# Rotary q without its second projection: the sine product's halves swapped on ScalarE, in a fused attention and mixture-of-experts kernel

## The chip, the cores and the metric

The kernel runs on one core of a Trainium2 chip. The metric is the device time of one execution in microseconds; lower is better. The core has TensorE (PE, which multiplies matrices and loads its weights through PEld), VectorE (DVE), ScalarE (ACT), GpSimd (POOL, which also issues the indirect DMAs) and SyncE (SP, which issues the plain DMAs). Each engine works through its own instruction list in order, and the lists are tied together by semaphores only.

## The reference

Inputs are 16 batches of 512 tokens of 128 features. First an attention block without a softmax, with 8 heads of 16 features:

```python
x = x + attn(layernorm(x))
# attn: q, k, v, gate = four 128x128 projections
q = q * cos + rotate_half(q) * sin
k = k * cos + rotate_half(k) * sin
num = einsum(q, einsum(k, v)) * scale + v.sum
den = einsum(q, k.sum) * scale + seq_len
o = (num / den + depthwise_conv5(v)) * gate
attn = o @ Wo.T
```

`rotate_half` takes the 16 features of a head, swaps their two halves of 8 and negates the half that comes to the front. Then a mixture of 8 experts, of which each token uses two: `x = x + ffn(layernorm(x))`.

## The kernel before

The kernel has two stages. In the attention stage every engine runs a function `step(i)` for i = -2 to 16, and each step works on several batches at once: batch i goes through its projections, batch i-1 through the attention product, batch i-2 leaves attention, batch i-3 is normed again and gets its gate values, and the rows of batch i-4 are scattered to the regions of their experts. In the expert stage 39 tiles of 512 rows run through the experts' two matmuls, and the results are gathered and added. The change lies in the attention stage alone; the expert stage starts when it ends.

The order inside a step is written out by hand, engine by engine, and it matters here:

- **PE** (`step`, L589): the v-sum product (L594) and K^T V of batch i-1 (L600); the q projection of batch i, which is three matmuls of 512 columns each, as high and low parts (`project`, L507); the same once more with the rows of Wq in swapped order, into the second half of `qp`; the ranks of batch i-4 (L532); the way out of attention for batch i-2 (L545); the first half of k and v; the attention product of batch i-1 (L627, L630), which overwrites `qp` and so waits until both q products of batch i have been read; the rest of k and v, the gate values, the gate projection, the transposes, and 15 matmuls of the convolution.
- **DVE** (`step`, L1175): masks K^T V (`kvbd`, L1184); `q_c` = q x cos (L1195); turns ranks into slots (`place`, L1122); the norm's shift `nb` (L1142); `q_s` = swapped q x sin (L1201); the residual; statistics; the division; `k_c`, `k_s`, with the halves of k swapped by reading; the output product `oT`; and then the routing of batch i-3 (`choose`, L1108): the largest values, `lg` = logits minus the largest (L1070), the indices of the largest, the one-hots, `pr`, `ohs`, and the weights.
- **ACT** (`step`, L796): norms, copies out of PSUM, and last the copy of the gate, `gT` (L831). In steps 0 to 4 it then rounds one or two experts' weights (`split_high`, L757), from which DVE makes the low parts at the end of its step (`split_low`, L1153).
- **POOL** (`step`, L920): `qrot` = `q_c` + `q_s` (L925), three scatters of rows, `ktok` = `k_c` + `k_s` (L931), five scatters (L916).

In steps 12 to 15 a small table is made as well, which names the first tiles of the expert stage. PE has three products for it (`early_table`, L565), which stand at the head of the step, ahead of K^T V. DVE reads each right after `kvbd` (`early_read`, L1283) and works the rest in between the routing.

## Time and profile before

| | us |
|---|---|
| median of 3 runs (518.46 to 521.24) | 520.4 |
| the profiled execution, its own time | 520.29 |
| span of its trace | 518.5 |

Busy shares of the span: PE 92%, PEld 76%, DVE 85%, POOL 62%, ACT 60%. The attention stage takes about the first 230 us of the span, and 12 of its steps, i = 4 to 15, run with everything in them. In these rows an instruction has its start, its length, its engine and line, what it writes and reads, and in brackets the idle time of its engine just before it and what ended that.

### The profile page before, as it was taken

What the parts mean: (1) busy time and instruction counts of PE and PEld (TensorE: products, weight loads), DVE (VectorE), ACT (ScalarE), POOL (GpSimd) and SP (SyncE); (2) the same over time, 40 slices, a digit from 0 to 9 for tenths busy, and PEclk for the clock granted to TensorE, in tenths of its full rate; (3) what the DMA queues carried; (4) which work ended last, traced back from release to release, by engine and by line L of the source; (5) the groups of instructions that cost most, each with busy time, mean ns of one, the idle gap of its engine ahead of it and who ended that gap; (6) DMA issues with size and microseconds to landing.
All of it is one profiled execution on the core that took longest, in us unless ns stands there. A gap on an engine that the chain in (4) does not pass through costs nothing. (4 is left out here: it accounts for less than half of the span.)

```text
span 518.5 us, 10044 instructions
## 1 busy us (share of the span) xinstructions
PE 476.3 (92%) x2680; PEld 393.7 (76%) x2680; DVE 440.2 (85%) x1427; ACT 312.8 (60%) x709; POOL 321.6 (62%) x303
## 2 busy tenths in 40 slices
PE   1999999999999989877898999999999989999993
PEld 1788878888888878766676778887888868778871
DVE  6779999999999998876786678888888979799995
ACT  3554544444444444246887677777777766767772
POOL 1221177777777776678166002888888887777773
PEclk9999999999999999997999799999999999999997
DMA  8835999978999811157279776999999999998965
GB/s 261 268 115 188 355 346 323 343 273 304 341 341 338 308 39 40 40 191 253 105 256 339 256 271 239 285 287 283 286 289 286 298 302 306 323 327 306 317 203 164
DMA packets 63816, 134.74 MB, mean 260 GB/s; under 512 B 8208, under 2 KB 22928, under 8 KB 58768
## 3 DMA queue, kind: packets, MB, share of 16 engines
q1 hardware_dynamic: 51984, 116.78, 63.4%
q0 software_dynamic: 11776, 17.32, 13.6%
q8 instruction: 22, 0.36, 0.3%
q14 instruction: 34, 0.28, 0.2%
HBM read 29.82 MB, written 63.09 MB: 179 GB/s over the span
## 5 line engine op out<-in xcount | busy, mean ns | idle before, releaser
L916 POOL DMA_INDIRECT rows_in<-yrow,slots x128 | 126.3, 987 | 48.0 <-issue 36.0
L1453 DVE TENSOR_TENSOR hl<-hf,hh 128x512 fp32r<-128x512 f32 x156 | 110.2, 707 | 9.9 <-ACT hh L879 4.8
L875 ACT ACTIVATE hf<-qp,wst 128x512 f32<-128x512 f32 x104 | 72.2, 694 | 39.8 <-PE qp L502 33.1
L1451 DVE CAST hh<-hf 128x512 fp32r<-128x512 f32 x144 | 66.4, 461 | 19.1 <-ACT hf L875 18.8
L959 POOL DMA_INDIRECT yrow<-rows_out,slots x40 | 42.4, 1060 | 50.2 <-DMA rows_out<-yo 37.9
L975 POOL DMA_INDIRECT xres<-rows_out,slots x32 | 50.7, 1585 | 9.8 <-issue 9.8
L925 POOL TENSOR_TENSOR qrot<-q_c,q_s 128x512 f32<-128x512 f32 x16 | 20.4, 1273 | 52.1 <-DVE q_s L1201 52.1
L762 ACT ACTIVATE yrow<-xres,nb,rs 128x128 f32<-128x128 f32 x64 | 26.4, 482 | 43.2 <-DVE nb L1142 43.2
L500 PE MATMUL qp<-xT_h,wst 128*128 128x512 f32 x104 | 46.1, 444 | 5.3 <-DMA wst<-wres 3.3
L875 ACT ACTIVATE hf<-kvp,wst 128x512 f32<-128x512 f32 x52 | 36.0, 692 | 20.9 <-PE kvp L502 17.1
L861 ACT ACTIVATE yo<-gate_wo,wv 128x128 f32<-128x128 f32 x156 | 44.2, 371 | 1.1 <-PE gate_wo L495 1.1
L502 PE MATMUL qp<-xT_l,wst 128*128 128x512 f32 x104 | 41.8, 402 | 0.0
L501 PE MATMUL qp<-xT_h,wst 128*128 128x512 f32 x104 | 41.5, 399 | 0.0
L969 POOL DMA_INDIRECT first_got<-rows_out,slots x32 | 32.8, 1024 | 9.8 <-issue 9.4
L500 PE MATMUL kvp<-hh,wst 128*128 128x512 f32 x80 | 32.8, 410 | 2.1 <-DVE hl L1453 1.8
L500 PE MATMUL conv<-xnT_h,wconv_h 128*128 128x512 f32 x80 | 32.8, 410 | 0.4
L500 PE MATMUL kv<-hh,wst 128*128 128x512 f32 x76 | 30.9, 406 | 2.4 <-DVE hl L1453 2.3
L501 PE MATMUL kvp<-hh,wst 128*128 128x512 f32 x80 | 31.8, 398 | 0.0
L502 PE MATMUL kvp<-hl,wst 128*128 128x512 f32 x80 | 31.8, 398 | 0.0
L501 PE MATMUL conv<-xnT_h,wconv_l 128*128 128x512 f32 x80 | 31.6, 395 | 0.0
L762 ACT ACTIVATE xn<-xres,nb,rs 128x128 f32<-128x128 f32 x64 | 26.4, 485 | 8.6 <-DVE nb L1142 8.6
L502 PE MATMUL conv<-xnT_l,wconv_h 128*128 128x512 f32 x80 | 31.5, 394 | 0.0
(223 smaller groups left out, 1348.6 us busy)
## 6 DMA issues: line engine op xcount, KB each, us to landing
wst<-wres SPq DMA_DIRECT2D x39, 1030.5 KB, 5.4
rows_out<-tail SPq DMA_DIRECT2D x28, 1280.0 KB
xg<-rows_in SPq DMA_DIRECT2D x39, 272.0 KB
rows_out<-yo SPq DMA_DIRECT2D x39, 256.0 KB, 3.0
wraw<-in_w_experts SPq DMA_DIRECT2D x8, 512.0 KB, 4.3
out_x<-xres SPq DMA_DIRECT2D x16, 256.0 KB
rows_in<-tail SPq DMA_DIRECT2D x11, 272.0 KB, 3.1
rows_in<-yrow,slots POOLq DMA_INDIRECT x128, 5.2
```

The costliest lines, as they stand in the source:

```text
L500: nc.tensor.matmul(dst, w_h, r_h, start=first, stop=False)
L501: nc.tensor.matmul(dst, w_l, r_h, start=False, stop=False)
L502: third = nc.tensor.matmul(dst, w_h, r_l, start=False, stop=last)
L762: last = nc.scalar.activation(dst[:, j, 0:D], xres[:, x_batch * SUB + j, :], ACT.Identity, bias=nb[o][:, at + j:at + j + 1], scale=rs[o][: ...
L861: last = nc.scalar.activation(yo[t % NBUF][:, j, :], TY[:, j * D:(j + 1) * D], ACT.Copy, scale=wv[t % NBUF][:, j:j + 1])
L875: nc.scalar.activation(hf[n % N_H][:], hbank(t, c), ACT.Silu, bias=b_part(wst[t % NBUF], c, 1)).then_inc(s["h_silu"], 1)
L916: nc.gpsimd.indirect_dma_start(rows_in, bass.IndirectOffsetOnAxis(ap=slots[:, f, k, j:j + 1], axis=0), rows_of(f)[:, j, :], None).then_inc ...
L959: nc.gpsimd.indirect_dma_start(got[b % N_GOT][:, j, :], None, rows_out, bass.IndirectOffsetOnAxis(ap=slots[:, b, 1, j:j + 1], axis=0)).the ...
L969: nc.gpsimd.indirect_dma_start(first_got[b % N_FIRST][:, j, :], None, rows_out, bass.IndirectOffsetOnAxis(ap=slots[:, b, 0, j:j + 1], axis ...
L975: nc.gpsimd.indirect_dma_start(xres[:, b * SUB + j, :], None, rows_out, bass.IndirectOffsetOnAxis(ap=slots[:, b, 0, j:j + 1], axis=0), com ...
L1451: nc.vector.tensor_copy(hh[n % N_H][:], hf[n % N_H][:]).then_inc(s["h_high"], 1)
L1453: nc.vector.tensor_tensor(hl[n % N_H][:], hf[n % N_H][:], hh[n % N_H][:].bitcast(F32), ALU.subtract).then_inc(s["h_low"], 1)
```

## The change

q and k are laid out by halves: the 64 features that stand in the first half of their head come first, then the other 64. The rows of Wq and Wk, the tables of sine and cosine and the head masks are put in that order ahead of the run. Then:

- PE makes one q projection, not two; the weights `w_proj` have four parts, not five.
- DVE multiplies the same q by a sine table that is rolled by half, and ACT copies the two halves of the product crosswise into a new tile `q_t`, at the end of its step behind `gT` and ahead of the expert weights.
- POOL adds `q_c` and `q_t`; this addition stands no longer at the head of POOL's step but behind `ktok` and two of the five scatters.
- `k_s` reads two blocks of 64 in place of 8 blocks of 8 for each token.
- DVE takes the indices of the largest values ahead of `lg`, not behind it.
- The small table's products move from the head of PE's step to behind `leave_attention`, and DVE's readings of them from behind `kvbd` to behind the residual.

```diff
-N_PROJ = 5
+N_PROJ = 4
+HALF = P // 2
...
+        q_t = sa("q_t", [P, S])
...
             def early_table(i):
                 if i == EARLY_AT:
+                    after(pe, "ks_masked", i)
                     after(pe, "rt", (EARLY_FROM - 1) * RT_STEPS + 9)
...
-                if i == EARLY_AT + 4:
-                    pe.wait_ge(s["table_e"], 2)
...
                     after(pe, "ktok_ready", c + 1)
                     after(pe, "ks_masked", c)
-                    early_table(i)
+                    early_wait(i)
                     for j in range(SUB):
...
                     project(qp[:, 0:512], 0, par, "q_psum")
-                    project(qp[:, 512:1024], 1, par, "qp_psum")
                 if on(i, 4):
                     rank(i - 4)
                 if on(i, 2):
                     leave_attention(i - 2)
+                early_table(i)
...
                     nc.scalar.copy(gT[par][:], GW[:]).then_inc(s["g_saved"], 1)
+                if on(i, 0):
+                    after(act, "q_sin", b + 1)
+                    after(act, "q_rot", b)
+                    nc.scalar.copy(q_t[0:HALF, :], q_s[HALF:P, :])
+                    nc.scalar.copy(q_t[HALF:P, :], q_s[0:HALF, :]).then_inc(s["q_turned"], 1)
                 for e in halved_in(i):
                     split_high(e)
...
-                if on(i, 0):
-                    after(pool, "q_sin", b + 1)
-                    after(pool, "num_psum", b - 1)
-                    nc.gpsimd.tensor_tensor(qrot[par][:], q_c[:], q_s[:], ALU.add).then_inc(s["q_rot"], 1)
...
                     nc.gpsimd.tensor_tensor(ktok[:], k_c[:], k_s[:], ALU.add).then_inc(s["ktok_ready"], 1)
                     if on(i, 4):
                         to_experts(f, 0, range(SUB - 1, SUB))
-                        to_experts(f, 1, range(SUB - 1))
+                        to_experts(f, 1, range(1))
+                    after(pool, "q_turned", b + 1)
+                    after(pool, "num_psum", b - 1)
+                    nc.gpsimd.tensor_tensor(qrot[par][:], q_c[:], q_t[:], ALU.add).then_inc(s["q_rot"], 1)
                     if on(i, 4):
-                        to_experts(f, 1, range(SUB - 1, SUB))
+                        to_experts(f, 1, range(1, SUB))
...
                 link(last, 5)
+                for j in range(n * SUB):
+                    last = nc.vector.max_index(top_at[:, j, :], top8[:, j, :], lgs[:, j, :])
+                link(last, 6)
                 after(dve, "ex_ready", b)
                 nc.vector.tensor_tensor(lg[:, w], lgs[:, w], top8[:, w, 0:1].to_broadcast([P, n * SUB, E]), ALU.subtract
                                         ).then_inc(s["lg_sub"], n)
-                for j in range(n * SUB):
-                    last = nc.vector.max_index(top_at[:, j, :], top8[:, j, :], lgs[:, j, :])
-                link(last, 6)
...
-                    early_read(i)
...
-                    after(dve, "qp_psum", b + 1)
-                    nc.vector.tensor_tensor(q_s[:], qp[:, 512:1024], sinT, ALU.mult).then_inc(s["q_sin"], 1)
+                    after(dve, "q_turned", b)
+                    nc.vector.tensor_tensor(q_s[:], qp[:, 0:512], sinT, ALU.mult).then_inc(s["q_sin"], 1)
...
                 if on(i, 2):
                     residual(d)
+                early_read(i)
...
                     def halves(v, t):
-                        return v.rearrange("p j (h t e) -> p j h t e", h=H, t=2)[:, :, :, t, :]
+                        return v[:, :, t * HALF:(t + 1) * HALF]
```

The new `early_wait(i)` holds the waits in steps 13 and 15 for DVE's reading of the table product in the step before.

## Rows read from the trace of the kernel before

**Rows 1.** Busy time of each engine in one step (i = 10), by stretches.

```profile
139.43:152.66 13.23, 13.03 (x90) 11.41 (x89) 12.48 (x59) 6.46 (x18) 10.28 (x10) 1.00 0.97 341
```

**Rows 2.** Timeline of PE in step 10: start, length, what, idle before.

```profile
139.43 0.39 PE L594 MATMUL kvp<-wproj_sb,xsum 128*128 128x128 f32 x2
...
141.25 0.39 PE L500 MATMUL qp<-xnT_h,wproj_h 128*128 128x512 f32 x1
...
141.94 0.19 PE L532 MATMUL rows<-oh,bef 128*128 128x32 bf16 x1
...
144.13 0.37 PE L627 MATMUL qp<-vrow,ends_r 128*128 128x272 f32 x1 [0.20 <-DVE q_s L1201]
...
152.66 0.38 PE L594 MATMUL kvp<-wproj_sb,xsum 128*128 128x128 f32 x2
```

**Rows 3.** Timeline of DVE from step 10 to the head of step 11.

```profile
140.81 0.29 DVE L1184 TENSOR_TENSOR kvbd<-kv,second_sb 128x128 f32<-128x128 f32 x1 [0.17 <-PE kv L600]
...
143.19 0.68 DVE L1201 TENSOR_TENSOR q_s<-qp,second_sb 128x512 f32<-128x512 f32 x1
...
149.38 0.89 DVE L1070 TENSOR_TENSOR lg<-lgs,top 128x32 f32<-128x32 f32 x1
...
152.89 0.26 DVE L1092 TENSOR_TENSOR ohs<-oh 128x32 f32<-128x32 f32 x1
...
154.03 0.29 DVE L1184 TENSOR_TENSOR kvbd<-kv,second_sb 128x128 f32<-128x128 f32 x1 [0.18 <-PE kv L600]
```

**Rows 4.** Waits from 60 to 230 us: total, times, longest.

```profile
PE qp L627 <- DVE q_s L1201: 4.5, 12, 1.3
```

**Rows 5.** Timeline of POOL in step 10.

```profile
143.96 1.27 POOL L925 TENSOR_TENSOR qrot<-q_c,q_s 128x512 f32<-128x512 f32 x1 [0.77 <-DVE q_s L1201]
...
148.92 1.29 POOL L931 TENSOR_TENSOR ktok<-k_c,k_s 128x512 f32<-128x512 f32 x1
```

**Rows 6.** Groups by line, POOL, step 10: busy, mean ns, idle before.

```profile
L916 POOL DMA_INDIRECT rows_in<-yrow,slots x8 | 7.7, 965 | 2.2 <-issue 2.2
```

**Rows 7.** One line's instructions: `lg`, lengths in ns, lowest, median, highest.

```profile
L1070 DVE TENSOR_TENSOR lg<-lgs,top x15: 173/899/1091, 55.5 to 245.9; 128x32 f32<-128x32 f32 x14, 128x64 f32<-128x64 f32 x1
```

**Rows 8.** Timelines of DVE and POOL in step 3, the shortest `lg`.

```profile
55.53 0.17 DVE L1070 TENSOR_TENSOR lg<-lgs,top 128x32 f32<-128x32 f32 x1
...
54.30 1.28 POOL L931 TENSOR_TENSOR ktok<-k_c,k_s 128x512 f32<-128x512 f32 x1 [3.23 <-DVE k_s L1241]
```

**Rows 9.** Timeline of ACT in step 10.

```profile
150.44 0.57 ACT L831 COPY gT<-gate_wo 128x512 f32<-128x512 f32 x1
```

**Rows 10.** Timelines of ACT, DVE and PE in steps 0 to 4.

```profile
31.40 2.01 ACT L757 CAST wres<-wraw 128x1024 fp32r<-128x1024 f32 x2
...
17.18 0.69 DVE L1236 TENSOR_TENSOR k_c<-kvp,tabk 128x512 f32<-128x512 f32 x1 [1.43 <-PE kvp L518]
...
32.49 2.36 DVE L1153 TENSOR_TENSOR wres<-wraw,wres 128x1024 fp32r<-128x1024 f32 x2 [0.33 <-ACT wres L757]
35.34 0.29 DVE L1184 TENSOR_TENSOR kvbd<-kv,second_sb 128x128 f32<-128x128 f32 x1 [0.48 <-PE kv L600]
...
36.80 0.68 DVE L1201 TENSOR_TENSOR q_s<-qp,second_sb 128x512 f32<-128x512 f32 x1
...
58.11 0.18 DVE L1088 TENSOR_TENSOR pr<-ex,red 128x32 f32<-128x32 f32 x1
...
60.39 0.28 DVE L1184 TENSOR_TENSOR kvbd<-kv,second_sb 128x128 f32<-128x128 f32 x1
...
38.13 0.29 PE L627 MATMUL qp<-vrow,ends_r 128*128 128x272 f32 x1
```

**Rows 11.** Timeline of DVE at the heads of steps 14 and 15.

```profile
195.78 0.29 DVE L1184 TENSOR_TENSOR kvbd<-kv,second_sb 128x128 f32<-128x128 f32 x1 [1.40 <-issue]
...
210.66 0.29 DVE L1184 TENSOR_TENSOR kvbd<-kv,second_sb 128x128 f32<-128x128 f32 x1 [1.18 <-PE kv L600]
```

**Rows 12.** Timeline of POOL at the end of the attention stage.

```profile
236.58 1.69 POOL L944 TENSOR_TENSOR rs<-ve,half 128x8 f32<-128x8 f32 x1
```

More of the change, by code:

```diff
@@ L271, in build @@
             st1_ready st2_ready mv1_ready mv2_ready ve_ready ln_log ln_rs nb_ready xn_ready xnT_psum xnTh_ready xnTl_ready
-            q_psum qp_psum q_sin q_rot kvp_psum k_sin ktok_ready vtok_ready conv_psum g_psum g_saved
+            q_psum q_sin q_turned q_rot kvp_psum k_sin ktok_ready vtok_ready conv_psum g_psum g_saved
             kv_psum vs_psum v_row v_low v_ends ks_masked num_psum rden_ready att_ready a_tr o_ready
@@ L515, in keys_values @@
                     dst = kvp[:, 2 * j * D:2 * (j + 1) * D]
-                    nc.tensor.matmul(dst, xnT_h[par][:, rows], wproj_h[:, 3:5, :], start=True, stop=False)
-                    nc.tensor.matmul(dst, xnT_h[par][:, rows], wproj_l[:, 3:5, :], start=False, stop=False)
-                    last = nc.tensor.matmul(dst, xnT_l[par][:, rows], wproj_h[:, 3:5, :], start=False, stop=True)
+                    nc.tensor.matmul(dst, xnT_h[par][:, rows], wproj_h[:, 2:4, :], start=True, stop=False)
+                    nc.tensor.matmul(dst, xnT_h[par][:, rows], wproj_l[:, 2:4, :], start=False, stop=False)
+                    last = nc.tensor.matmul(dst, xnT_l[par][:, rows], wproj_h[:, 2:4, :], start=False, stop=True)
                 return last
@@ L563, in _, with early_wait @@
             early = KV[:, 2 * D:2 * D + RE]
+            def early_wait(i):
+                if i in (EARLY_AT + 1, EARLY_AT + 3):
+                    pe.wait_ge(s["early_read"], (i - EARLY_AT + 1) // 2)
             def early_table(i):
                 if i == EARLY_AT:
+                    after(pe, "ks_masked", i)
                     after(pe, "rt", (EARLY_FROM - 1) * RT_STEPS + 9)
@@ L570, in early_table @@
                                      start=True, stop=True).then_inc(s["cum_psum_e"], 1)
-                if i == EARLY_AT + 1:
-                    pe.wait_ge(s["early_read"], 1)
                 if i == EARLY_AT + 2:
+                    after(pe, "ks_masked", i)
                     pe.wait_ge(s["touch_e"], 1)
@@ L576, in early_table @@
                 if i == EARLY_AT + 3:
-                    pe.wait_ge(s["early_read"], 2)
+                    after(pe, "ks_masked", i)
                     pe.wait_ge(s["pick_e"], 1)
@@ L593, in step @@
                     after(pe, "vtok_ready", c + 1)
-                    nc.tensor.matmul(kvp[:, 0:D], xsum[o][:].to_broadcast([P, P]), wproj[:, 4, :], start=True, stop=True).then_inc(s["vs_psum"], 1)
+                    nc.tensor.matmul(kvp[:, 0:D], xsum[o][:].to_broadcast([P, P]), wproj[:, 3, :], start=True, stop=True).then_inc(s["vs_psum"], 1)
                     after(pe, "ktok_ready", c + 1)
                     after(pe, "ks_masked", c)
-                    early_table(i)
+                    early_wait(i)
                     for j in range(SUB):
@@ L648, in step @@
                         after(pe, "x2_ready", i - 1)
-                    project(GW[:], 2, par, "g_psum")
+                    project(GW[:], 1, par, "g_psum")
                 if on(i, -1):
@@ L1165, in split_convolution @@
                 dve.wait_ge(s["late_in"], 16)
-                nc.vector.tensor_tensor(wconv[:], lrows, wproj[:, 4:5, :].to_broadcast([P, TAPS, D]),
+                nc.vector.tensor_tensor(wconv[:], lrows, wproj[:, 3:4, :].to_broadcast([P, TAPS, D]),
                                         ALU.mult).then_inc(s["wsplit"], 1)
@@ L1463 @@
 RT_STEPS = 11
+BY_HALF = np.arange(D).reshape(H, 2, DK // 2).transpose(1, 0, 2).reshape(-1)
 LAST_STEP = N_TILES + ADD_LAG + 4
@@ L1473, in rope_tables @@
     sign = np.where(np.arange(DK) < DK // 2, -1.0, 1.0).astype(np.float32)
-    cos = np.tile(np.cos(emb).astype(np.float32), (1, H))
-    sin = np.tile(np.sin(emb).astype(np.float32) * sign[None, :], (1, H))
+    cos = np.tile(np.cos(emb).astype(np.float32), (1, H))[:, BY_HALF]
+    sin = np.tile(np.sin(emb).astype(np.float32) * sign[None, :], (1, H))[:, BY_HALF]
     return cos, sin
@@ L1483, in head_masks @@
     each = (head[:, None] == np.arange(H)[None, :]).astype(np.float32)
-    return np.concatenate([full, each], axis=1) * np.float32(DK ** -0.5)
+    return (np.concatenate([full, each], axis=1) * np.float32(DK ** -0.5))[BY_HALF]
 def constants():
@@ L1494, in constants @@
     return {
-        "cos_t": cos.T, "sin_t": sin.T, "head_mask": head_masks(), "ident": np.eye(P, dtype=f),
+        "cos_t": cos.T, "sin_t": np.roll(sin, HALF, axis=1).T, "head_mask": head_masks(), "ident": np.eye(P, dtype=f),
         "tables_k": np.stack([cos, sin]).reshape(2, SUB, P, D).transpose(2, 0, 1, 3),
@@ L1515 @@
     g = {n: np.asarray(v) for n, v in inputs.items()}
-    rot = np.arange(D).reshape(H, 2, DK // 2)[:, ::-1].reshape(-1)
     wq, wk, wv, wg = (g[f"L0_attn_{n}"] for n in ("Wq", "Wk", "Wv", "Wg"))
@@ L1524 @@
         "x": g["L0_attn_hidden_states"].reshape(N_TOK, D),
-        "w_proj": np.concatenate([wq.T, wq[rot].T, wg.T, wk.T, wv.T], axis=1),
+        "w_proj": np.concatenate([wq[BY_HALF].T, wg.T, wk[BY_HALF].T, wv.T], axis=1),
         "w_o": g["L0_attn_Wo"].T,
```

## The prediction

> **What bounds the kernel now.** I read the busy time of one full step first, then the timelines of PE, DVE, POOL and ACT in that step, and then the waits. The reader is to see that no engine binds alone. In step 10 PE is busy for 13.03 of 13.23 us and DVE for 12.48 [rows 1]; each looks full, and each stops once. PE waits 0.20 us at L627 for DVE's `q_s`, and DVE waits 0.17 and 0.18 us at `kvbd` for PE's K^T V [rows 2, 3]. The first wait stands in 12 of the steps between 60 and 230 us [rows 4]. So the step is a loop that passes from PE to DVE and back:
>
> - PE from L627 to L594 of the next step: 152.66 - 144.13 = 8.53 us, dense.
> - From L594 over K^T V to DVE's `kvbd`: 140.81 - 139.43 = 1.38 us.
> - DVE from `kvbd` over `q_c`, the placing, the shift and `q_s` to PE's L627: 144.13 - 140.81 = 3.32 us, dense.
>
> The sum is 13.23 us, the whole step [rows 2, 3]. What isn't in one of these three pieces has slack: PE's work between K^T V and L627, DVE's between `q_s` and the next `kvbd` (about 0.2 us), all of ACT, and POOL as long as its own list fits.
>
> **The change, part by part.** I make the sum against the profiled execution, 520.29 us (span 518.5 and 1.8 around it), 0.1 below the median of the runs.
>
> *The q projection.* Three matmuls and their weight loads go in each of 16 steps: from 141.25 to 141.94, 0.69 us a step [rows 2], 11.0 us in all. They lie between K^T V and L627, that is under DVE's 3.32 us piece, which the change doesn't shorten in steps 4 to 11: `kvbd`, `q_c`, placing, shift and `q_s` stay in this order and length (`q_s` reads the other bank of `qp`, with as many elements; I take its 0.68 us). So PE comes to L627 0.69 us earlier and waits 0.89 us there in place of 0.20. I book nothing for steps 4 to 15; if DVE's piece weren't there the price would be the 11.0 us.
>
> The Trainium skill ("Perfetto Trace Analysis", section "Identifying the Most-Contended Engine") says to find the engine with the highest occupancy, TensorE by its weight loads and its share of peak, and to work on that first; 11.41 of 13.23 us of loads would make PE that engine. By it the sum would be the second rival below; the loop of rows 2 and 3 speaks against it.
>
> *`lg` behind the indices.* `lg` takes 0.89 us in step 10 and 0.899 at the median, but 0.17 at the least [rows 3, 7]. In step 10 it starts at 149.38 and ends at 150.27, when POOL's `ktok` (148.92 and 1.29) has just ended; in step 3 it starts when `ktok` (54.30 and 1.28) is all but over, and takes 0.17 [rows 3, 5, 8]. So a DVE instruction with both inputs in SBUF stands still while POOL adds two tiles. Eight index instructions now go ahead of it and it falls behind `ktok`'s end: 0.72 us of DVE per step. That lies in DVE's tail, off the loop, so alone it buys nothing in a full step; it enlarges DVE's slack from 0.2 to 0.9 us.
>
> *`qrot`'s new place.* It used to run from 143.96 beside DVE work that reads PSUM [rows 5]. Now it follows two ACT copies behind `gT`, which ends at 151.01 [rows 9]. The trace has no such copy: between 0.5 us (half of a pair of expert casts, 2.01 for two of 1024 columns, is 1.0; half the columns again [rows 10]) and 0.57 (`gT`, 512 columns [rows 9]); I take 1.1 us for both. With the 0.09 us that POOL needs after its releaser, `qrot` runs from about 152.2 to 153.5. DVE, 0.72 us earlier than now, is then at `ohs` (152.89 - 0.72 = 152.17), and `ohs`, like `lg`, has both inputs in SBUF. If it is held until 153.5 it is 0.6 us later than now, the wait at `kvbd` covers 0.2, and the loop grows by 0.4 us; if it slips in ahead, a later instruction of that kind is held and the loss is between 0 and 0.2. Bounds 0 and 0.4; nearest row `lg`, which was held for all that was left of POOL's addition; I take 0.2 us in each of steps 6 to 12, +1.4 us (0 to +2.8).
>
> The queues: POOL has 8 scatters of 0.965 + 0.28 us and two additions, 12.5 of 13.2 us [rows 5, 6]. The first three scatters may now start once the slots are there, `qrot` is passed by `ktok` and two scatters, and the three scatters behind it end ahead of the next slots. PE needs `qrot` at the next L627, at 157.4, DVE needs it at the next `q_c`, at 154.8: both covered. The ACT copies lie in ACT's idle time (it works 6.46 us a step [rows 1]).
>
> *Steps 0 to 5.* Here the copies are not free, because ACT's expert casts stand behind them and DVE's low parts wait for these, 0.33 us even now [rows 10]. In step 1 the casts start 1.1 us later, and `qrot` runs right behind the copies and holds the low parts (two SBUF inputs) some 0.35 us more. They end 1.45 us later; `kvbd` of step 2 had 0.48 us of waiting to give, so it comes 0.95 later, at 36.3. From `kvbd` to the end of `q_s` are 2.14 us, and 0.26 to L627 as in step 10: 38.65, where PE now passes without a wait at 38.13 [rows 10]. That is +0.5 us, and as much in the next step. In step 3 `qrot` falls on `ohs` and what follows `pr`, and nothing covers it: from 58.1 to 60.4 DVE is dense, so most of 1.27 us, +1.1. In step 5 the gain at `lg` and the two delays cancel (+0.1). In the first step PE and DVE gain (DVE waits 1.43 us there for PE [rows 10], and weights and their split are a fifth smaller) what the copies cost: 0. Sum of steps 0 to 5: +2.2. Without any holding by POOL it is about -0.7, with the worst places +3.2.
>
> *The small table.* At `kvbd` of steps 14 and 15 DVE idles 1.40 and 1.18 us because PE stood waiting for DVE's table work before K^T V [rows 11]. These stalls go, and the readings behind `kvbd` (two of about 0.2 us, one of 0.26, estimated) leave the loop. What is late next is DVE itself: it gains 0.72 at `lg` and loses up to 1.3 to `qrot`, 0.6 net. Step 14: -1.40 + 0.6 - 0.2 = -1.0; step 15: -1.18 + 0.6 - 0.3 = -0.9; step 13, where DVE has no wait to give, +0.6 - 0.2 = +0.4. Sum -1.5 (without holding -3.5; at worst -1.0).
>
> *End of the stage.* POOL's power for the last norm (L944) starts at 236.58 behind a dense row of scatters [rows 12]; one more addition than now lies ahead of the last ones. Between 0 and 0.6 us; I take +0.2. `k_s` by blocks of 64 has as many elements as before; what it might save falls into DVE's slack behind `q_s`: 0.
>
> Sum: +2.2 + 1.4 - 1.5 + 0.2 = +2.3, that is **522.6 us**.
>
> **The rivals.** *The short routing work slips past `qrot`:* the holding costs nothing anywhere, because `qrot` starts after `ohs` and its kind are through. For it: DVE's tail is short instructions of 0.1 to 0.3 us and misses by as little as 0.1 us decide; against it: `lg`, of the same 128x32, was held in nearly every step. Then -0.7 + 0 - 3.5 + 0.2 = -4.0: 516.3 us.
>
> *PE binds after all:* the whole 0.69 us comes off each step. For it: 13.03 of 13.23 us busy; against it: the wait at L627 is already there. 520.3 - 11.0 = 509.3 us.
>
> *`qrot` starts ahead of `ohs` in every step* (the slower side): one mechanism, POOL's hold on DVE; it decides if the copies are done before 152.1 on step 10's clock, that is if each takes under 0.55 us. Then 0.4 us in steps 6 to 12, 3.2 in the early ones, -1.0 in the table's, 0.6 at the end: +5.6, 525.9 us. The Trainium skill ("SBUF — State Buffer", section "Who interferes with whom") has casts and tensor-scalar instructions hold, and be held, at that port as well; by it `ve` and the cast behind `ohs` would be caught too and make this rival likelier, while no row here shows such a pair.
>
> **How the numbers follow.** A measurement of this kernel tells about 0.5%, 2.6 us, from no change: 517.8 to 523.0 is the same. The forecast has 0.49, with 520.5 to 524.5 as its own range, of which 0.29 lies below 523.0 and 0.20 above. The first rival has 0.30 (0.26 faster, 0.04 same), PE as the bound 0.06 (faster), `qrot` ahead everywhere 0.15 (slower). So faster 0.32, same 0.33, slower 0.35. The range, 515.0 to 526.5, leaves out the second rival and the outer parts of the first and third, together under 0.2.
>
> **What would show it.** Right: steps 6 to 11 last 13.2 to 13.6 us; PE's wait at L627 grows to 0.9 us or more; `lg` takes 0.2 us, and `ohs`, `pr` or a neighbour takes about a microsecond while `qrot` runs; the expert low parts of steps 1 to 3 wait over 1 us for ACT; no wait of PE for the table's tiles. Wrong: steps of 12.6 us (PE binds), no long instruction in DVE's tail (first rival), `kvbd` no longer at the end of a PE wait, or POOL late with `ktok`.

## The result, and the profile after

The changed kernel takes 524.99 us (median of 4 runs, 524.33 to 525.94) against 519.76 for the kernel before on the same chip (4 runs, 518.46 to 521.24): a ratio of 1.0095, interval 1.0063 to 1.0127. It is slower by about 1%; 522.6 had been forecast, 2.4 us too little: inside the range of 515.0 to 526.5, but above the 520.5 to 524.5 that the forecast had as its own. The profiled execution took 524.39 us with a span of 522.2, 4.1 and 3.7 us more than before.

Busy time of step 10 of the changed kernel, columns as in [rows 1]:

```profile
142.87:156.30 13.43, 12.32 (x87) 10.85 (x86) 12.83 (x59) 7.70 (x20) 10.25 (x11) 1.00 0.95 333
```

PE has 0.71 us less to do than in [rows 1], and the step is 0.20 us longer. The timeline of PE in this step, and then its wait between 60 and 224 us (total, times, longest), show where PE's gain went; they answer to [rows 2] and [rows 4]:

```profile
142.87 0.39 PE L599 MATMUL kvp<-wproj_sb,xsum 128*128 128x128 f32 x2
...
143.90 0.48 PE L502 MATMUL qp<-xnT_h,wproj_h 128*128 128x512 f32 x1
...
144.69 0.19 PE L534 MATMUL rows<-oh,bef 128*128 128x32 bf16 x1
...
147.78 0.36 PE L632 MATMUL qp<-vrow,ends_r 128*128 128x272 f32 x1 [1.11 <-DVE q_s L1209]
```

```profile
PE qp L632 <- DVE q_s L1209: 14.1, 12, 1.5
```

The wait for `q_s` was 4.5 us in twelve waits and is 14.1. DVE no longer waits at `kvbd`. Its timeline, from the end of step 9's routing to the end of step 10's, answers to [rows 3]:

```profile
142.38 0.19 DVE L1101 TENSOR_TENSOR ohs<-oh 128x32 f32<-128x32 f32 x1
142.60 1.29 DVE L1038 TENSOR_SCALAR ve<-mv 128x8 f32<-128x8 f32 x1
...
144.43 0.29 DVE L1193 TENSOR_TENSOR kvbd<-kv,second_sb 128x128 f32<-128x128 f32 x1
...
146.85 0.68 DVE L1209 TENSOR_TENSOR q_s<-qp,second_sb 128x512 f32<-128x512 f32 x1
...
153.77 0.18 DVE L1082 TENSOR_TENSOR lg<-lgs,top 128x32 f32<-128x32 f32 x1
...
156.06 1.27 DVE L1038 TENSOR_SCALAR ve<-mv 128x8 f32<-128x8 f32 x1
```

And POOL's and ACT's, which answer to [rows 5] and [rows 9]:

```profile
142.59 1.27 POOL L943 TENSOR_TENSOR qrot<-q_c,q_t 128x512 f32<-128x512 f32 x1 [0.53 <-ACT q_t L841]
...
156.04 1.26 POOL L943 TENSOR_TENSOR qrot<-q_c,q_t 128x512 f32<-128x512 f32 x1 [0.48 <-ACT q_t L841]
```

```profile
154.71 0.62 ACT L840 COPY q_t<-q_s 64x512 f32<-64x512 f32 x1
155.34 0.62 ACT L841 COPY q_t<-q_s 64x512 f32<-64x512 f32 x1
```

`lg` takes 0.18 us in place of 0.89. `ve`, the norm's variance plus epsilon, an instruction of 128x8, takes 1.29 us, and it ends when POOL's `qrot` ends (142.60 + 1.29 = 143.89; 142.59 + 1.27 = 143.86). Before the change it took 0.17 us:

```profile
153.19 0.17 DVE L1029 TENSOR_SCALAR ve<-mv 128x8 f32<-128x8 f32 x1
```

In the changed kernel `ve` takes 1.27 to 1.29 us at the end of each step from 3 to 13, and in the kernel before 0.15 to 0.17 in every step. An instruction that stands like this until another engine's is done is called held here. So one held instruction went and another came: -0.71 and +1.12 us of DVE per step, +0.41, of which the wait at `kvbd` covered 0.18; the step grew by 0.20.

The v-sum product opens PE's work in each step, so its starts give the difference between the two profiled executions, step by step:

| PE instruction | before | after | difference |
|---|---|---|---|
| v-sum product, i = 1 | 21.59 | 20.93 | -0.66 |
| i = 6 | 86.48 | 89.05 | +2.57 |
| i = 13 | 179.29 | 183.20 | +3.91 |
| i = 16 | 222.66 | 224.12 | +1.46 |
| last attention product (L627, L632), i = 16 | 224.93 | 226.61 | +1.68 |
| first transposes of the first expert tile (L495, L497) | 235.35 | 238.97 | +3.62 |
| the same of the last expert tile | 496.90 | 500.24 | +3.34 |

So the early steps lose 2.6 us, steps 6 to 12 another 1.3, the table's steps give 2.5 back, and the way from the last attention product to the first expert tile loses 1.9. In the expert stage the difference wanders between +1.3 and +5.4 and ends near where it began.

### The profile page after: what moved, and what is told of

It is laid out like the page before. It is cut to its first block, busy times and chain, and to the rows that moved or that the text cites. A ratio compares the mean times of both kernels' runs of the same rounds, so it can differ in the third digit from the quotient of the medians.

```text
span 522.2 us, 9996 instructions
## 1 busy us (share of the span) xinstructions
PE 469.0 (90%) x2632; PEld 387.3 (74%) x2632; DVE 444.5 (85%) x1427; ACT 332.5 (64%) x741; POOL 319.2 (61%) x303
## 3 DMA queue, kind: packets, MB, share of 16 engines
q0 software_dynamic: 11776, 17.32, 13.2%
## 4 chain that ended last, share of the span: by engine, by line
PE 38%; DMA 5%; SPq 2%; issue 2%; POOL 1%; DVE 1%; ACT 1%; POOLq 0%; ACTq 0%; DVEq 0%
PE kvp L502 5%; PE kvp L504 4%; PE kvp L503 4%; DMA wst<-wres 4%; PE qp L504 4%; PE qp L502 4%; PE qp L503 4%; PE kv L502 3%; PE kv L504 3%; PE kv L503 3%; PE gate_wo L497 3%; PE conv L497 3%; POOL first_got L978 1%; ACT yo L871 1%; POOL more_got L968 1%
## 5 line engine op out<-in xcount | busy, mean ns | idle before, releaser
L926 POOL DMA_INDIRECT rows_in<-yrow,slots x128 | 124.8, 975 | 56.9 <-issue 34.8
L937 POOL TENSOR_TENSOR ktok<-k_c,k_s 128x512 f32<-128x512 f32 x16 | 20.5, 1284 | 46.5 <-DVE k_s L1250 46.5
```

The lines of the kernel that those rows point to most:

```text
L926: nc.gpsimd.indirect_dma_start(rows_in, bass.IndirectOffsetOnAxis(ap=slots[:, f, k, j:j + 1], axis=0), rows_of(f)[:, j, :], None).then_inc ...
```

## Experiments

Ratios are against the kernel before, run on the same chips in the same session, with their intervals. "End of attention" is the start of the last attention product of step 16 in the profile (before 224.93, changed kernel 226.61).

| run | median us | ratio (interval) | steps 6 to 11, us | end of attention |
|---|---|---|---|---|
| changed kernel | 524.99 | 1.0095 (1.0063 to 1.0127) | 13.43 to 13.47 | 226.61 |
| one projection | 520.38 | 1.0015 (0.9987 to 1.0043) | 13.15 to 13.18 | 223.02 |
| indices first | 519.18 | 0.9983 (0.9959 to 1.0007) | 13.23 to 13.26 | 221.79 |
| table moved | 516.94 | 0.9929 (0.9902 to 0.9957) | 13.23 to 13.27 | 222.52 |
| both moves | 519.15 | 0.9978 (0.9955 to 1.0001) | 13.22 to 13.26 | 219.86 |
| addition later | 536.72 | 1.0316 (1.0269 to 1.0363) | 13.73 to 15.73 | 238.06 |
| casts first | 523.13 | 1.0059 (1.0029 to 1.0089) | 13.43 to 13.60 | 226.03 |
| sine first | 531.07 | 1.0221 (1.0178 to 1.0263) | 13.79 to 13.88 | 230.91 |
| the three together | 537.87 | 1.0336 (1.0292 to 1.0379) | 13.49 to 16.22 | 238.23 |
| copies early | 522.57 | 1.0043 (1.0016 to 1.0070) | 13.47 to 13.73 | 223.42 |
| copies early, placing last | 519.40 | 0.9956 (0.9930 to 0.9983) | 12.73 to 13.16 | 217.79 |
| copies after yT, placing last | 519.89 | 0.9991 (0.9959 to 1.0022) | 13.35 to 14.98 | 224.52 |
| before: table moved, placing last | 524.24 | 1.0086 (1.0056 to 1.0116) | 13.79 to 13.98 | 228.19 |

### One projection, in the kernel before

```diff
                     project(qp[:, 0:512], 0, par, "q_psum")
-                    project(qp[:, 512:1024], 1, par, "qp_psum")
...
-                    after(dve, "qp_psum", b + 1)
-                    nc.vector.tensor_tensor(q_s[:], qp[:, 512:1024], sinT, ALU.mult).then_inc(s["q_sin"], 1)
+                    nc.vector.tensor_tensor(q_s[:], qp[:, 0:512], sinT, ALU.mult).then_inc(s["q_sin"], 1)
```

> The kernel before with the second q projection left out and nothing else changed: the sine product reads the first projection, so q is not rotated rightly (this part of the computation is changed). Theory (loop PE to DVE and back; the projection lies under DVE's 3.32 us from kvbd to q_s): steps 6 to 11 stay at 13.2 us, PE waits about 0.9 us at L625 for q_s in place of 0.20, and the time is that of the kernel before within 1.5 us. Rival (PE binds): 0.69 us off each of 16 steps, steps of 12.5 us, 11 us less. Second question, the end of the attention stage: if PE's clock falls earlier there because PE has less to do, this kernel shows it too, with the eight matmuls of the output projection of the last batch at 1.9 us in place of 1.16 and about 2 us lost; if the fall comes from something else in the change, they stay at 1.16.

PE's timeline at the heads of steps 10 and 11 of this kernel:

```profile
142.26 0.36 PE L626 MATMUL qp<-vrow,ends_r 128*128 128x272 f32 x1 [0.81 <-DVE q_s L1199]
...
150.79 0.38 PE L594 MATMUL kvp<-wproj_sb,xsum 128*128 128x128 f32 x2
```

The wait takes what the projection gave: 0.81 us in place of 0.20, and the step is 13.15 us (150.79 - 137.64), 0.08 shorter. In time, 0.15% above before with an interval that holds no change. Taking 0.69 us of PE's work out of every full step is worth nothing while DVE's piece lies beside it; the rival that PE binds is out by 11 us. Steps 1 to 3, which are not full, do get shorter, by 0.24 to 0.35 us each, and the attention stage ends 1.9 us sooner, but 1.2 of this is lost again by the first expert tile. The second question had the answer "low": the output projection's matmuls take 2.08 us here. The run on the table below has both projections and shows the same, so this is no sign of the projection.

### The two moves, each in the kernel before and both

Of the table's move the core is:

```diff
-                    early_table(i)
+                    early_wait(i)
                     for j in range(SUB):
...
                     leave_attention(i - 2)
+                early_table(i)
...
-                    early_read(i)
                 if on(i, 0):
...
                     residual(d)
+                early_read(i)
```

and of the indices' move, the `lg` lines go behind the `max_index` lines, as in the change.

> The kernel before with the indices of the largest values taken ahead of lg, nothing else. Theory: lg falls behind the end of POOL's ktok and takes 0.18 in place of 0.90 us; DVE's wait at kvbd grows from 0.2 to 0.9 us; steps stay at 13.2 us; 0 to 1 us less in all. Rival (DVE, busy 12.5 of 13.2 us, binds): 0.7 us off each of 12 steps, 8 us less.

> The kernel before with the small table's products and readings moved to the middle of the step, nothing else. Theory: the 1.40 and 1.18 us of DVE's idle time at kvbd of steps 14 and 15 go, and the readings (0.2 to 0.3 us each) leave the loop: 3 us less. Rival (DVE itself is late there, as lg is still held): 1 to 1.5 us less.

> The kernel before with both of these moves and the two q projections as they were. Theory: about the sum of the two, 3 to 4 us less than before (516 to 517), so faster than the kernel before and 8 us faster than the changed one, whose other part (one projection, copies on ScalarE, the addition's new place) then costs 8 us. Rival: these two moves bring nothing without the rest, 520.

DVE in step 9 with the indices first, its wait at `kvbd` and then `lg`:

```profile
126.62 0.29 DVE L1184 TENSOR_TENSOR kvbd<-kv,second_sb 128x128 f32<-128x128 f32 x1 [0.89 <-PE kv L600]
...
135.95 0.17 DVE L1073 TENSOR_TENSOR lg<-lgs,top 128x32 f32<-128x32 f32 x1
```

`lg` lost 0.7 us and the wait at `kvbd` gained 0.7: the step stays at 13.24 us. DVE did not bind before. In time it is 0.17% less, within the interval of no change. The attention stage ends 3.1 us sooner all the same, since step 5 (13.53 in place of 14.35) and the table's steps, where DVE is late, do profit; 1.9 of these 3.1 us are lost again by the first expert tile.

DVE with the table moved, `kvbd` of steps 14 and 15, and PE's output projection of the last batch:

```profile
195.00 0.29 DVE L1188 TENSOR_TENSOR kvbd<-kv,second_sb 128x128 f32<-128x128 f32 x1
...
208.52 0.28 DVE L1188 TENSOR_TENSOR kvbd<-kv,second_sb 128x128 f32<-128x128 f32 x1
```

```profile
228.81 2.08 PE L545 MATMUL gate_wo<-late_sb,oT 128*128 128x128 f32 x8 [0.84 <-DVE oT L1250]
```

The idle 1.40 and 1.18 us of [rows 11] are gone. Steps 14 and 15 last 13.39 and 13.23 us in place of 14.67 and 14.89, and the time falls by 3.3 us, 0.71%: the lowest median of all the kernels here, and it is one part of the change alone. It also shows PE's low clock at the end with both q projections in place (2.08 us for eight matmuls that took 1.16 before).

With both moves the attention stage ends 5.1 us sooner, but the time is only 1.1 us less, interval from 2.3 us less to no change. Of the parts tried alone, the table is the only one that pays clear of the noise. Part of what the two together win is lost behind the attention stage; 0.7 us of it goes to the indices' place itself, as the part on the end of the stage shows.

### The addition later, the casts first, the sine first, in the changed kernel

```diff
-        q_c = sa("q_c", [P, S])
+        q_c = [sa(f"q_c{i}", [P, S]) for i in range(2)]
...
-                        to_experts(f, 1, range(1))
+                        to_experts(f, 1, range(2))
                     after(pool, "q_turned", b + 1)
...
-                        to_experts(f, 1, range(1, SUB))
+                        to_experts(f, 1, range(2, SUB))
...
-                    after(dve, "q_rot", b)
+                    after(dve, "q_rot", b - 1)
```

> The changed kernel with POOL's addition qrot one scatter later in POOL's list, and two buffers for q_c so that DVE's next q_c needn't wait for it. Theory (the addition holds DVE's ve, 1.27 in place of 0.17 us, and so makes DVE the bound): ve is back at 0.17, steps 6 to 11 at 13.2 us in place of 13.45, the wait of DVE at kvbd is back; 0.2 us off each of 8 steps, 1 us off steps 4 and 5 each, 3 to 4 us less than the changed kernel (521). Rival (the addition is not what holds ve, or it then holds the next instruction with inputs in SBUF): steps of 13.45 us, no change.

DVE and POOL of this kernel at the end of step 6:

```profile
103.84 0.17 DVE L1038 TENSOR_SCALAR ve<-mv 128x8 f32<-128x8 f32 x1
103.92 1.98 DVE L1105 CAST oh<-ohs 128x32 bf16<-128x32 f32 x1
```

```profile
104.57 1.28 POOL L943 TENSOR_TENSOR qrot<-q_c,q_t 128x512 f32<-128x512 f32 x1
```

`ve` is free, and the instruction behind it is caught: the cast of the one-hots stands until 105.90, with POOL's addition ending at 105.85. In the next step it is `cum`, 1.68 us. My theory for this run fell; half of the rival holds (the next instruction is held), and its price, no change, was too low. One scatter more was too little to get behind DVE's routing, and the hold at its end is longer (1.98 for 1.29). The slots come later too, and POOL then waits 1.34 us for them; that these delays add up to all of the 12 us is not shown. That a cast record starts 0.65 us ahead of the addition is in the rows; what holds it in that time they don't tell.

```diff
+                for e in halved_in(i):
+                    split_high(e)
                 if on(i, 0):
                     after(act, "q_sin", b + 1)
...
                     nc.scalar.copy(q_t[HALF:P, :], q_s[0:HALF, :]).then_inc(s["q_turned"], 1)
-                for e in halved_in(i):
-                    split_high(e)
```

> The changed kernel with ScalarE's copies of the sine product behind the rounding of the expert weights in steps 0 to 4, not ahead of it. Theory: the low parts of steps 1 and 2 wait 0.3 us for ACT in place of 1.7, steps 2 and 3 begin 0.5 us earlier each; about 1.5 us less than the changed kernel. Rival: the copies are then late for POOL and qrot for DVE's next q_c, or qrot holds the low parts: no gain.

DVE and POOL with the casts first, in steps 1 and 3 to 4:

```profile
32.30 2.36 DVE L1162 TENSOR_TENSOR wres<-wraw,wres 128x1024 fp32r<-128x1024 f32 x2 [0.33 <-ACT wres L762]
...
60.34 1.04 DVE L1194 TENSOR_SCALAR kvbd<-second_sb,kv 128x8 f32<-128x8 f32 x1
```

```profile
59.22 2.14 POOL L943 TENSOR_TENSOR qrot<-q_c,q_t 128x512 f32<-128x512 f32 x1 [3.87 <-ACT q_t L843]
```

The low parts wait 0.33 us again (1.73 in the changed kernel), and steps 2 and 3 are 0.66 and 0.59 us shorter, as the theory had it. Then step 4 is 1.10 us longer: there the addition meets DVE's low part (59.00 and 1.23 long), is held by it (2.14 us in place of 1.27), and in turn holds the second instruction of `kvbd`. So the gain comes as forecast and most of it goes back, near the second half of the rival, with the two engines' parts turned round. The ratio's interval overlaps with the changed kernel's.

```diff
                     nc.vector.tensor_tensor(q_c[:], qp[:, 0:512], cosT, ALU.mult)
+                    after(dve, "q_turned", b)
+                    nc.vector.tensor_tensor(q_s[:], qp[:, 0:512], sinT, ALU.mult).then_inc(s["q_sin"], 1)
                     if on(i, 4):
                         place(i - 4)
                     if has_ln(i - 1):
                         shifts(i)
-                    after(dve, "q_turned", b)
-                    nc.vector.tensor_tensor(q_s[:], qp[:, 0:512], sinT, ALU.mult).then_inc(s["q_sin"], 1)
```

> The changed kernel with DVE's q_s right behind q_c, ahead of the placing and the norm's shift. That takes 0.9 us out of DVE's part of the loop. Theory: in the changed kernel DVE alone binds (13.45 us dense, with ve held for 1.1 us), so the steps stay at 13.4 us, PE's wait at L632 falls from 1.1 to 0.2 us or less, and the time is within 1.5 us of the changed kernel. Rival (the loop through PE still binds): steps of 12.6 us, 9 us less.

PE's waits in step 9 of this kernel:

```profile
134.98 0.36 PE L632 MATMUL qp<-vrow,ends_r 128*128 128x272 f32 x1 [0.19 <-DVE q_s L1205]
...
137.51 0.66 PE L497 MATMUL rows<-first_sb,yrow 128*128 128x128 f32 x4 [1.11 <-ACT yrow L767]
```

The wait at L632 fell to 0.19 us as forecast, and a new one stands three groups on: the norm's shift `nb` is now 0.62 us later behind `kvbd`, ACT's `yrow` waits for it, and PE for `yrow`. Behind PE, DVE waits 0.43 us for `k_c`'s keys and then still has its held `ve`. Neither theory nor rival had this second chain; the steps are 13.85 us.

> The three edits together. Theory: with ve free DVE needs 11.8 us and PE 12.35 us a step, the loop is 8.5 + 1.4 + 2.4 = 12.3 us, and POOL's eight scatters and two additions need 12.5 to 12.7 us, so that POOL or PE binds at 12.6 us: 0.8 us off each of about 12 steps, 3 us off the early ones; 11 to 13 us less than the changed kernel (511 to 513), and faster than the kernel before. Rival (the gains don't add, since the scatters, now later, hold back the next step): 519 to 521.

All three together, 537.87 us: the rival's direction, but far past its size. The addition again meets the routing's end, where the cast is held for 1.97 to 1.99 us in two of three steps and `cum` for 1.05 in the third, and PE waits for `yrow` as well.

### Copies early, and the placing last, in the changed kernel

```diff
                 if on(i, 3):
                     rows_normal(e)
+                if on(i, 0):
+                    after(act, "q_sin", b + 1)
+                    after(act, "q_rot", b)
+                    nc.scalar.copy(q_t[0:HALF, :], q_s[HALF:P, :])
+                    nc.scalar.copy(q_t[HALF:P, :], q_s[0:HALF, :]).then_inc(s["q_turned"], 1)
...
-                    to_experts(f, 0, range(SUB - 1 if on(i, 0) else SUB))
+                    to_experts(f, 0, range(2 if on(i, 0) else SUB))
                 if on(i, 0):
+                    after(pool, "q_turned", b + 1)
+                    after(pool, "num_psum", b - 1)
+                    nc.gpsimd.tensor_tensor(qrot[par][:], q_c[:], q_t[:], ALU.add).then_inc(s["q_rot"], 1)
+                    if on(i, 4):
+                        to_experts(f, 0, range(2, SUB - 1))
```

> The changed kernel with ScalarE's two copies right behind the rows it makes for the experts (yrow), that is beside DVE's statistics, and POOL's addition qrot behind the first two scatters of the step, ahead of ktok, so that it runs beside DVE's division and k_c, which read PSUM. Theory (what costs is the addition beside DVE's routing, where it holds whichever instruction with SBUF on both sides comes next, and the copies ahead of the expert casts): ve takes 0.17 in place of 1.27 us, steps 6 to 11 are at 13.2 us again, the low parts of steps 1 and 2 no longer wait 1.7 us for ACT; the attention stage ends 4 to 5 us sooner than in the changed kernel and the time is 520 to 521 us. Rival (the copies delay yT, or qrot delays ktok, and PE or DVE waits for these): steps of 13.5 us or more, 525 or more.

DVE at the end of step 9 and the head of step 10, and then PE in step 9 of this kernel:

```profile
139.78 0.17 DVE L1038 TENSOR_SCALAR ve<-mv 128x8 f32<-128x8 f32 x1
...
141.42 0.29 DVE L1193 TENSOR_TENSOR kvbd<-kv,second_sb 128x128 f32<-128x128 f32 x1 [0.96 <-PE kv L605]
```

```profile
131.16 0.37 PE L632 MATMUL qp<-vrow,ends_r 128*128 128x272 f32 x1 [0.81 <-DVE q_s L1209]
...
134.04 1.06 PE L561 MATMUL rows<-late_sb,yT 128*128 128x8 f32 x8 [0.32 <-ACT yT L790]
```

The theory of the hold is shown here: with the addition beside DVE work that reads PSUM, `ve` takes 0.17 us and DVE is idle 0.96 us at `kvbd`, so DVE no longer binds. The attention stage ends 3.2 us sooner than in the changed kernel, but the gain lies in steps 1 to 5, 4.5 us shorter together; steps 6 to 12 gain nothing. They are not 13.2 but 13.5 us, as the rival had it: PE waits 0.32 us for `yT`, which the copies delay, and that lies on the loop's PE piece (8.53 + 0.32 + 1.38 + 3.32 = 13.55). In time 522.57, between the two.

```diff
-                    if on(i, 4):
-                        place(i - 4)
                     if has_ln(i - 1):
                         shifts(i)
                     after(dve, "q_turned", b)
                     nc.vector.tensor_tensor(q_s[:], qp[:, 0:512], sinT, ALU.mult).then_inc(s["q_sin"], 1)
+                    if on(i, 4):
+                        place(i - 4)
```

> The same, and DVE's order behind q_c is shift, q_s, placing (not placing, shift, q_s). The norm's shift isn't later than before, unlike in the run that put q_s ahead of both. Theory: the loop's DVE piece loses the placing's 0.85 us; with one q projection PE (12.4 us) has room, so steps 6 to 11 fall to 12.5 to 12.8 us and PE or POOL (12.6 us with its gaps) binds; about 6 to 8 us less than the run above, 513 to 515 us, faster than the kernel before. Rival (slots are 0.7 us later and POOL's scatters, or the rows that wait for them, become the bound): steps of 13.2 us or more, 520 or more.

Steps of 12.73 to 13.16 us: only now is the removed projection worth something, because DVE's piece of the loop is 0.85 us shorter and PE has the room (with two projections it is busy for 13.03 us a step [rows 1]). The attention stage ends 7.1 us sooner than before the change and 8.8 sooner than with it. The time, 519.40 us, is only 0.44% below before; the profiled execution was the fastest of its kind, 515.01, so its trace flatters this kernel. `lg` is held here by `ktok`:

```profile
135.06 1.22 DVE L1082 TENSOR_TENSOR lg<-lgs,top 128x32 f32<-128x32 f32 x1
```

```profile
134.92 1.31 POOL L942 TENSOR_TENSOR ktok<-k_c,k_s 128x512 f32<-128x512 f32 x1
```

> The run with early copies and the placing last, but with ScalarE's copies behind yT, not ahead of it, and the addition qrot behind three scatters. There PE waited 0.31 us for yT in each step and nothing else of its own; lg stood 1.2 us beside ktok. Theory (yT was late because of the copies): that wait goes and the steps fall from 12.75 to 13.1 us to about 12.5 to 12.8, 3 us less in the attention stage. Rival (the copies are then ahead of xn, and PE waits for the transposes of xn, or DVE for k_c, instead): 12.8 us or more, no gain.

The two lines of copies stand one place further down in ACT's step, and `qrot` behind three scatters. The wait for `yT` went, and a new one of 0.8 us a step stands in its place, ahead of PE's transposes of `xn` (total, times and longest from 89 to 175 us):

```profile
PE rows L497 <- ACT lgs L795: 4.9, 6, 0.9
```

So the rival holds, and the gain of the run before is gone. ACT's 1.25 us of copies cost something at each of the three places tried: at the step's end, ahead of `yT` and behind it.

> The kernel before, two q projections and POOL's addition at the head of the step, with the small table moved and DVE's order q_c, shift, q_s, placing. Theory (an addition on POOL holds a DVE instruction with SBUF on both sides, whichever is next): the addition now starts when the placing's tmp is due, tmp takes about 1.1 us in place of 0.22, DVE needs 13.4 us a step and steps 6 to 11 are at 13.3 to 13.5 us, in spite of the shorter loop: no faster than the run with the table alone (517), rather 2 us slower. Rival (the order alone decides; the loop loses 0.85 us and PE's 13.05 us bind): steps of 13.05 us, 2 to 3 us faster than that run.

DVE and POOL in step 9 of this kernel, the kernel before with the small table moved, the placing last on DVE and no change on POOL:

```profile
132.56 1.33 DVE L1134 TENSOR_TENSOR tmp<-oh,rk 128x64 f32<-128x64 f32 x1
```

```profile
132.51 1.29 POOL L929 TENSOR_TENSOR qrot<-q_c,q_s 128x512 f32<-128x512 f32 x1 [0.16 <-DVE q_s L1202]
```

`tmp` took 0.22 us in the kernel before. The hold is met at yet another instruction, as the theory said, and the steps are 13.79 to 13.98 us, 0.5 above what I gave it; by the ratios the run is 1.6%, some 8 us, slower than with the table alone, where I gave it 2.

## Why the prediction was right, point by point

**The projection, booked at nothing.** Right: PE's wait grew from 0.20 to 1.11 us (0.89 forecast; the other 0.2 is the step's growth, which PE waits out), and the run with this edit alone is 0.15% from before with no change in its interval. The loop of [rows 2, 3] was the right reading, not the busy shares. The prediction weighed a rule of the Trainium skill against it ("Perfetto Trace Analysis", section "Identifying the Most-Contended Engine"), by which TensorE is judged by its weight loads and the other engines by their occupancy. By these two numbers of [rows 1] the engine is DVE with 12.48 us, not PE with 11.41 us of loads, so the prediction misread it; and the runs bear out neither, since 0.7 us off DVE alone (indices first) or 0.69 us off PE alone left the time within the interval of no change.

**`lg` and `k_s`.** Right in full steps: `lg` takes 0.18 us, and that alone buys no time there. At the end of the stage the indices' place costs 0.69 us, which the prediction had left out (see there). `k_s`, booked at nothing, takes 0.74 us in step 10 of both kernels.

**`qrot`'s place, steps 6 to 12.** The size agreed, +1.34 us (3.91 - 2.57) against +1.4, 0.20 us a step against 0.2, in part by luck. The victim was another: I named `ohs`, with "both inputs in SBUF", as the kind that is held; `ohs` slips in ahead (0.19 us, at 142.38) and `ve`, which has one input, is held for the whole addition. The copies took 0.62 us each, not 0.55, and the addition starts 0.21 us behind `ohs`; the case "if it slips in ahead, a later instruction of that kind is held" came, and at the upper end of the 0 to 0.2 us given for it, because the very next instruction is of a kind that is held too. And the 0.4 us that I gave a held `ohs` was too much by its own rows: I took its held end, 153.5, against its start in [rows 3], 152.89; against its end, 153.15, it is 0.35 us, of which the wait at `kvbd` covers 0.2. The addition came later than forecast, 13.17 us into the step (156.04 - 142.87) and not 12.8, and that made up for it. The Trainium skill's page "SBUF — State Buffer" (section "Who interferes with whom") has casts and tensor-scalar instructions among those that can contend. The traces agree, with `ve` at 1.29 us for 0.17 and the cast `oh` at 1.98 for 0.17; the prediction had said that no row showed such a pair.

**Steps 0 to 5.** Forecast +2.2, measured +2.57. The low parts wait 2.05, 1.73 and 1.70 us for ACT, as these rows of DVE in steps 0, 1 and 2 show (before, 0.53 in step 0 and 0.33 in step 1 [rows 10]):

```profile
21.17 2.48 DVE L1162 TENSOR_TENSOR wres<-wraw,wres 128x1024 fp32r<-128x1024 f32 x2 [2.05 <-ACT wres L762]
...
34.00 2.49 DVE L1162 TENSOR_TENSOR wres<-wraw,wres 128x1024 fp32r<-128x1024 f32 x2 [1.73 <-ACT wres L762]
...
46.81 2.48 DVE L1162 TENSOR_TENSOR wres<-wraw,wres 128x1024 fp32r<-128x1024 f32 x2 [1.70 <-ACT wres L762]
```

The steps from 2 to 5 grew by 0.64, 0.56, 1.12 and 0.14 us against 0.5, 0.5, 1.1 and 0.1 forecast. Two misses nearly cancel in them: in step 1 the low parts wait 1.40 us longer for ACT, where 1.1 was forecast, and the addition holds them for only 0.13 us (2.49 for 2.36), where 0.35 was. For the first step the prediction had booked the gain and the copies' cost at nothing together, and so they came: the first v-sum product stands 0.66 us earlier, and step 1, for which the delayed low parts of step 0 come late, is 0.77 us longer. But that product stands anywhere from 20.45 to 22.52 us in the profiles of this study, so the 0.66 may be no effect of the change. The casts-first run shows that the ACT delay is the cause in steps 2 and 3.

**The small table.** Forecast -1.5, measured -2.45 (1.46 - 3.91): +0.11, -1.23 and -1.33 in steps 13, 14 and 15, against +0.4, -1.0 and -0.9. Right in kind, and shown alone by the run with the table moved.

**The end of the stage.** This is the term that was mis-sized: +0.2 (0 to 0.6) forecast, +2.2 measured (3.62 - 1.46), 1.9 of it from the last attention product on. The prediction looked for it in POOL's list, and it is not there: POOL's power comes at 238.82, 2.24 us later than in [rows 12], while PE's own rows below are 2.4 and 2.8 us late and PE does not wait for it. The timeline of PE at the end of the changed kernel's attention stage, and then of the kernel before:

```profile
232.25 1.93 PE L547 MATMUL gate_wo<-late_sb,oT 128*128 128x128 f32 x8 [0.84 <-DVE oT L1255]
235.32 1.12 PE L497 MATMUL rows<-first_sb,yrow 128*128 128x128 f32 x4 [1.14 <-ACT yrow L767]
237.11 1.88 PE L561 MATMUL rows<-late_sb,yT 128*128 128x8 f32 x8 [0.67 <-ACT yT L790]
```

```profile
230.56 1.16 PE L545 MATMUL gate_wo<-late_sb,oT 128*128 128x128 f32 x8 [0.85 <-DVE oT L1246]
232.94 0.66 PE L495 MATMUL rows<-first_sb,yrow 128*128 128x128 f32 x4 [1.23 <-ACT yrow L762]
234.27 1.09 PE L559 MATMUL rows<-late_sb,yT 128*128 128x8 f32 x8 [0.68 <-ACT yT L785]
```

Two things make up the 1.9 us, and the first is the indices' place. After the last batch no `ktok` runs beside `lg`, so `lg` takes 0.19 us in either order, and the index instructions ahead of it only make it 0.69 us later behind the start of the output projection (`gate_wo`). ACT's `ex` waits for `lg`, `yrow` stands behind `ex`, and PE's transposes wait for `yrow`. ACT in the changed kernel, and then before:

```profile
233.49 0.23 ACT L799 ACTIVATE ex<-lg 128x32 f32<-128x32 f32 x1 [2.00 <-DVE lg L1082]
```

```profile
231.12 0.23 ACT L794 ACTIVATE ex<-lg 128x32 f32<-128x32 f32 x1 [1.06 <-DVE lg L1070]
```

The second is PE's clock, which falls from its upper level, 2.4 GHz, to the lower, 1.2 GHz: the granted clock from 232 to 234 us is 0.61 in the changed kernel and 1.00 before; from 234 to 236 it is 0.50 (the lower level throughout) and 0.79. So three groups that ran at the upper level before run at the lower, and they take 0.77, 0.46 and 0.79 us longer.

Two runs tell the causes apart. PE in the kernel with one projection, which has the old order and the low clock, and then in that with both moves, which has the indices first and the high clock during the output projection:

```profile
228.64 2.08 PE L545 MATMUL gate_wo<-late_sb,oT 128*128 128x128 f32 x8 [0.84 <-DVE oT L1244]
231.03 1.12 PE L495 MATMUL rows<-first_sb,yrow 128*128 128x128 f32 x4 [0.31 <-ACT yrow L761]
```

```profile
225.49 1.16 PE L545 MATMUL gate_wo<-late_sb,oT 128*128 128x128 f32 x8 [0.84 <-DVE oT L1250]
228.55 0.66 PE L495 MATMUL rows<-first_sb,yrow 128*128 128x128 f32 x4 [1.91 <-ACT yrow L766]
```

From the start of the output projection to `yrow`'s transposes it is 2.39 us in the first and 3.06 in the second, whatever the clock; before it was 2.38, in the changed kernel 3.07, and every profile here with the indices first has 3.06 to 3.08. So the slow output projection only fills a wait. The sum is 0.69 us for the indices' place and 0.46 and 0.79 for the clock in the two groups behind, 1.94 in all.

What lets the clock fall sooner the rows don't tell. From 226 to 230 us PE is busy for 2.72 us in the changed kernel and 2.55 before, from 230 to 232 for 1.41 and 1.16. It is not the number of q projections: the output projection's matmuls take 1.16 us in three profiles (before, both moves, copies after `yT`), 1.57 with the indices first, and 1.93 to 2.08 in the others, with two projections (the table moved) as with one. From the last attention product to the first expert tile every other kernel here takes 0.4 to 2.2 us longer than the kernel before, faster ones too: of the 2.4 us that the table's move has won by the end of attention 0.5 are left at the first expert tile, and of the 7.1 of the best loop 5.2.

**Sum.** Forecast +2.2 + 1.4 - 1.5 + 0.2 = +2.3; by the same four stretches +2.57 + 1.34 - 2.45 + 2.16 = +3.62 at the first expert tile, +4.1 in the time. The rivals: the routing did not slip past the addition as a whole, PE did not bind, and the third's condition did not come either, since `ohs` got in ahead; something is held in nearly every full step all the same, at half its price. That the time lies nearer to the third's 525.9 us than to 522.6 is owed to the end of the stage, not to `qrot`.

**What stays open.** What lets the clock fall sooner or later at the end of the stage. And what the expert stage does with a lead: with both moves 4.1 us at its first tile become 2.1 at the end of the span and 1.1 in the medians; PE's few waits of 1.1 to 1.7 us for expert weights, and its clock behind them, come only in part at the same tiles in each profile. With one profile for each kernel I can't say more.

## What to carry to other kernels

Find the loop of waits that makes up a step before pricing a saved instruction: 0.69 us of PE in every step bought nothing until a run had shortened DVE's piece of the same loop, and then steps fell to about 12.8 us. Place a POOL addition of two SBUF tiles by what DVE does at that moment: in these runs it held nothing beside DVE work on PSUM, statistics and index instructions, and pushed about elsewhere it caught the next small instruction for up to 2 us. Look at the last step by itself: a new order that costs nothing in a full step made the chain behind the last batch 0.69 us longer. Try the parts of a bundle one by one: here one part alone (the table) was 0.7% faster than the start and the bundle 1% slower.

## What the runs showed of the hardware

- While POOL adds two 128x512 tiles (1.27 to 1.30 us), these DVE instructions were held to its end: `lg` (1.22 us for 0.17), `tmp` (1.33 for 0.22), `cum` in bf16 (1.68 for 0.17), all with two SBUF inputs; `ve`, a tensor-scalar with one (1.29 for 0.17); the cast `oh` (1.98 for 0.17); and the tensor-scalar of `kvbd` (1.04 for 0.23), whose tensor is in SBUF and only whose scalar is in PSUM. DVE's products and sums with a PSUM tensor of 128x512 (0.68 to 0.76 us), its statistics (0.28) and its index instructions (0.16) kept their times beside the same additions.
- It goes both ways: where DVE's low part of a weight (1.23 us) came first, POOL's addition took 2.14 us in place of 1.27.
- A copy of 64 partitions by 512 on ACT, from SBUF, takes 0.62 us, a copy of 128 by 512 (`gT`), from PSUM, 0.57: here half the partitions were not cheaper. No run has both from the same memory.
